# Weight-stationary up projections in the shared and expert feed-forward of a Macaron block

### What is the reference?

```python
B, S, DIM, INTER, E, K, SHARED_INTER = 4, 256, 512, 128, 16, 2, 256
def ffn(x):                                   # x: 1024 x 512
    scores = softmax(x @ router_w + router_b) + router_bias
    # best 2 of 4 groups of experts, then the best K = 2 experts in them
    gate = scatter(scores of the two chosen experts)      # 1024 x 16
    y = 0
    for e in range(E):
        h = silu(x @ ew1[e] + eb1[e]) * (x @ ew2[e] + eb2[e])      # 512 -> 128
        y = y + gate[:, e:e+1] * (h @ ew3[e] + eb3[e])             # 128 -> 512
    z = (silu(x @ sw1 + sb1) * (x @ sw2 + sb2)) @ sw3 + sb3        # 512 -> 256 -> 512
    return y + z
x = x + 0.5 * ffn(layernorm(x))
x = x + attention(layernorm(x))
x = x + 0.5 * ffn(layernorm(x))               # same weights
```

### What was edited?

It does the following.

- The shared expert's up products have the weights stationary (128 x 128 blocks) and the transposed tokens of two tiles moving (256 columns). One "half step" computes 128 of the 256 hidden channels for a pair of tiles, so the hidden values come out transposed and the transposes behind them go. The biases lie along the partitions and are applied by ScalarE's activation and a VectorE instruction with a scalar operand.
- The expert jobs' up products have the weights stationary too (8 blocks of 128 x 128, each with 128 moving columns in place of 4 token blocks with 256 columns). ScalarE copies the job's weights (1024 elements in each partition) into one of two buffers `wj` first. The bias product, `h_turn` and ScalarE's copy of the transposed hidden tile go; a small product with a one-hot matrix fetches the biases of all jobs at once.
- The first half step of the last pair of shared tiles (6 and 7) goes ahead of the jobs in both feed-forwards; the second stays behind them.
- The splitting of the biases into three bf16 parts and their trip through DRAM go. The wait for all experts' weights before the first job becomes one for the groups that the first three jobs need.
- Jobs are run one half step less ahead on TensorE (order turn j+2, up j+1, down j); `LAST` goes from 4 to 5. In the second feed-forward the additions for tiles 0 and 1 come before that of shared tile 6.

```diff
...
-LAST = LEAD - 1
+LAST = LEAD
...
-        b12_dram = nc.dram_tensor("b12_dram", (3, E + 2, 2 * INTER), BF16).ap()
...
-        b12x = sb("b12x", [3, (E + 2) * 2 * INTER], BF16)
+        eb = sb("eb", [E, 2 * INTER])
+        wj = sb("wj", [P, 2, KC, 2 * INTER])
+        shb = sb("shb", [P, 2, SHARED // P])
...
+        hidden = (hT, hh)
...
+            sp.dma_start(shb[:, 0, :], sb1.rearrange("(c p) -> p c", p=P), allow_slow_non_contiguous=True).then_inc(sem("shb_in"), 16)
+            sp.dma_start(shb[:, 1, :], sb2.rearrange("(c p) -> p c", p=P), allow_slow_non_contiguous=True).then_inc(sem("shb_in"), 16)
...
-            sp.dma_start(b12f[0:E, 0:INTER], eb1).then_inc(sem("bias_in"), 16)
-            sp.dma_start(b12f[0:E, INTER:2 * INTER], eb2).then_inc(sem("bias_in"), 16)
-            sp.dma_start(b12f[E:E + 1, :], sb1.rearrange("(a d) -> a d", a=1)).then_inc(sem("bias_in"), 16)
-            sp.dma_start(b12f[E + 1:E + 2, :], sb2.rearrange("(a d) -> a d", a=1)).then_inc(sem("bias_in"), 16)
-
-            sp.wait_ge(sem("bias_split"), 5)
-            sp.dma_start(b12_dram.rearrange("k e f -> e k f"), b12p).then_inc(sem("bias_out"), 16)
+            sp.dma_start(eb[:, 0:INTER], eb1).then_inc(sem("bias_in"), 16)
+            sp.dma_start(eb[:, INTER:], eb2).then_inc(sem("bias_in"), 16)
             experts_in(sp, 0, 1)
-            sp.wait_ge(sem("bias_out"), 16)
-            sp.dma_start(b12x[:], b12_dram.rearrange("k e f -> k (e f)")).then_inc(sem("bias_out"), 16)
...
             for j in range(LEAD):
                 gather(j)
-            for j in range(LEAD, JOBS_LEAST + 2):
+            for j in range(LEAD, JOBS_LEAST + 1):
                 gather(j)
                 scatter_known(j - LEAD)
             for i in range(JOBS_LEAST // 2 + 1, JOBS // 2 + 1):
                 with pool.If_lt(pool.to_reg(i - 1 - AHEAD), pool.to_reg(rest)):
-                    for j in (2 * i, 2 * i + 1):
+                    for j in (2 * i - 1, 2 * i):
                         gather(j)
                         scatter_known(j - LEAD)
             for k in range(LAST):
-                done = pool.to_reg(2 * rest + k + 2)
+                done = pool.to_reg(2 * rest + k + 1)
                 pool.wait_ge(sem("rowl"), f + 1)
                 pool.wait_ge(sem(f"y_sb{f}"), done)
-                par = (k + 1) % 2
+                par = k % 2
...
             def shared_silu(t):
                 act.wait_ge(sem("s_gu"), NT * f + t + 1)
-                act.activation(sg[:, t % 2, :], ps[:, PS_GU + t % 2, 0:SHARED], ACT.Silu).then_inc(sem("s_silu"), 1)
+                if f == 0 and t == 0:
+                    act.wait_ge(sem("shb_in"), 32)
+                act.activation(sg[:, t % 2, :], ps[:, PS_GU + t % 2, 0:SHARED], ACT.Silu, bias=shb[:, 0, t % 2:t % 2 + 1]).then_inc(sem("s_silu"), 1)
             if f == 1:
                 for t in range(EARLY):
             act.wait_ge(sem("lg"), f + 1)
             act.activation(t16[:].rearrange("p t e -> p (t e)"), lg[:].rearrange("p t e -> p (t e)"), ACT.Exp).then_inc(sem("rexp"), 1)
             def shared(first, last):
-                for t in range(first, last + 1):
-                    if t > first:
-                        act.wait_ge(sem("s_ht"), NT * f + t)
-                        act.copy(hT[:, (t - 1) % 2, :], ps[:, PS_HT, SHARED * ((t - 1) % 2):SHARED * ((t - 1) % 2 + 1)]).then_inc(sem("s_hT"), 1)
-                    if t == 4 and first == 0:
+                for t in range(first, last):
+                    if t == 4 + f:
                         for n in range(2):
                             act.wait_ge(sem("gt"), 2 * f + n + 1)
                             act.copy(gateT[:, 4 * n:4 * n + 4, :].rearrange("e t q -> e (t q)"), ps[0:GROWS, PS_XT + n, :]).then_inc(sem("gateT"), 1)
-                    if t < last and not (f == 1 and t < EARLY):
+                    if not (f == 1 and t < EARLY):
                         shared_silu(t)
             shared(0, FIRST)
             def silu(j, par):
                 act.wait_ge(sem(f"gu{f}"), j + 1)
-                act.activation(sg[:, par, 0:INTER], ps[:, PS_GU + par, 0:INTER], ACT.Silu).then_inc(sem(f"silu{f}"), 1)
-
-            def h_copy(j, par):
-                act.wait_ge(sem(f"ht{f}"), j + 1)
-                act.copy(hT[:, par, 0:INTER], ps[:, PS_HT, P * par:P * par + P]).then_inc(sem(f"hT{f}"), 1)
-
-            def body(j, par):
-                silu(j + 1, 1 - par)
-                h_copy(j, par)
-                gather_copy(j + 2, par)
+                act.activation(sg[:, par, 0:INTER], ps[:, PS_GU + par, 0:P], ACT.Silu, bias=ebj[:, 0, ds(j, 1)]).then_inc(sem(f"silu{f}"), 1)
+
+            def weights_copy(j, par, e):
+                if not (type(j) is int and j < 2):
+                    act.wait_ge(sem(f"gu{f}"), j - 1)
+                act.copy(wj[:, par].rearrange("p c f -> p (c f)"), w12[:, ds(e, 1)].rearrange("p a c f -> p (a c f)")).then_inc(sem(f"wj{f}"), 1)
+
+            def expert(j):
+                return act.value_load(jex[0:1, ds(j, 1)], min_val=0, max_val=E - 1)
+
             act.wait_ge(sem("jex"), f + 1)
             rest = act.value_load(jm[:], min_val=JOBS_LEAST // 2 - AHEAD, max_val=JOBS // 2 - AHEAD)
+            first = [expert(j) for j in range(3)]
+            if f == 0:
+
+                act.wait_ge(sem("need"), 1)
+                counts = [act.value_load(need[0:1, g - 1:g], min_val=1, max_val=49) for g in range(1, E // EG)]
+                act.wait_ge(sem("ew_in0"), 48)
+                for g in range(1, E // EG):
+                    act.wait_ge(sem(f"ew_in{g}"), counts[g - 1])
+            weights_copy(0, 0, first[0])
+            weights_copy(1, 1, first[1])
+            act.wait_ge(sem("job_bias"), f + 1)
+            act.copy(ebj[:].rearrange("p n j -> p (n j)"), ps[:, PS_HT, 0:2 * JP]).then_inc(sem("ebj"), 1)
+            shared_silu(FIRST)
             gather_copy(0, 0)
+            gather_copy(1, 1)
+            act.wait_ge(sem("ebj"), f + 1)
             silu(0, 0)
-            gather_copy(1, 1)
-            body(0, 0)
-            body(1, 1)
+            gather_copy(2, 0)
+            weights_copy(2, 0, first[2])
+            if f == 0:
+                for g in range(1, E // EG):
+                    act.wait_ge(sem(f"ew_in{g}"), 49)
             with act.Fori(0, rest + 1) as i:
-                body(2 * i + 2, 0)
-                body(2 * i + 3, 1)
-            h_copy(2 * rest + 4, 0)
-            shared(FIRST, NT)
+                e3 = expert(2 * i + 3)
+                silu(2 * i + 1, 1)
+                gather_copy(2 * i + 3, 1)
+                weights_copy(2 * i + 3, 1, e3)
+                e4 = expert(2 * i + 4)
+                silu(2 * i + 2, 0)
+                gather_copy(2 * i + 4, 0)
+                weights_copy(2 * i + 4, 0, e4)
+            silu(2 * rest + 3, 1)
+            silu(2 * rest + 4, 0)
+            shared(FIRST + 1, NT)
...
             def shared_h(t):
                 dve.wait_ge(sem("s_silu"), NT * f + t + 1)
-                dve.tensor_tensor(hh[:, t % 2, :], ps[:, PS_GU + t % 2, SHARED:], sg[:, t % 2, :], ALU.mult).then_inc(sem("s_h"), 1)
+                if f == 0 and t == 0:
+                    dve.wait_ge(sem("shb_in"), 32)
+                if t >= 4:
+                    dve.wait_ge(sem("s_z"), NT * f + 2 * (t // 2) - 2)
+                dve.scalar_tensor_tensor(out=hidden[t // 2 % 2][:, t % 2, :], in0=ps[:, PS_GU + t % 2, SHARED:],
+                                         scalar=shb[:, 1, t % 2:t % 2 + 1], in1=sg[:, t % 2, :],
+                                         op0=ALU.add, op1=ALU.mult).then_inc(sem("s_h"), 1)
...
+            def jobs_of_experts():
+
+                dve.tensor_scalar(of_job[:], jexf[:], cf[0:E, C_PIDX:C_PIDX + 1], None, ALU.is_equal).then_inc(sem("of_job"), 1)
+
+            def weights_needed():
+
+                link(dve.tensor_tensor(later[:], iota[0:1, EG:E:EG], bc(jexf[0:1, 2:3], [1, E // EG - 1]), ALU.is_le))
+                dve.tensor_scalar(need[:], later[:], 48.0, 1.0, ALU.mult, ALU.add).then_inc(sem("need"), 1)
...
             groups(lambda: None if f == 1 else shared_h(0))
             if f == 0:
                 shared_h(1)
-            shared_x(0)
             experts()
             shared_h(2)
-            shared_x(1)
+            if f == 1:
+                shared_h(3)
             gates()
-            shared_h(3)
-            shared_x(2)
-            slots(lambda: (shared_h(4), shared_x(3)))
-            shared_h(5)
-            shared_x(4)
+            shared_x(0)
+            if f == 0:
+                slots(lambda: (shared_h(3), shared_x(1)))
+                shared_h(4)
+            else:
+                slots(lambda: (shared_h(4), shared_x(1), shared_x(2)))
+                shared_h(5)
             token_list()
+            jobs_of_experts()
+            if f == 0:
+                weights_needed()
+                shared_x(2)
+                shared_h(5)
+            shared_x(3)
```

(240 more changed lines are left out.)

6 lines of the change are left out of this document (2 added, 4 removed).

### What did one profiled run look like?

The page is one execution under the profiler, slowest core; times in us unless marked ns, Lnnn a source line. Parts: engine busy times, 40 slices in busy tenths (PEclk is TensorE's granted clock), DMA queues, the critical chain, the costliest instruction groups (busy, mean ns, idle before and its releaser), DMA issues.

```text
span 498.3 us, 7954 instructions
## 1 busy us (share of the span) xinstructions
PE 438.6 (88%) x2540; PEld 261.6 (52%) x2541; DVE 257.5 (52%) x723; ACT 153.2 (31%) x316; POOL 167.8 (34%) x234
## 2 busy tenths in 40 slices
PE   1899969999998998889998998989989789999990
PEld 1534346676635766556654653436434366667530
DVE  5465712222249965888866866332387403222337
ACT  0511112323211322256643644734221113232210
POOL 1801124555323752344332422520000215555410
PEclk9999989999998999999999999899999969999996
DMA  7999924433369569232221000101200123433377
GB/s 233 321 345 315 307 87 125 151 109 121 109 235 363 147 154 197 57 105 72 68 73 44 25 5 1 68 22 43 86 0 0 43 64 127 148 102 129 106 263 285
DMA packets 48837, 65.50 MB, mean 131 GB/s; under 512 B 6756, under 2 KB 28156, under 8 KB 48762
## 3 DMA queue, kind: packets, MB, share of 16 engines
q1 hardware_dynamic: 40277, 42.61, 27.0%
q0 software_dynamic: 6528, 19.72, 12.5%
q10 hardware_dynamic: 2000, 2.76, 1.9%
HBM read 47.66 MB, written 19.82 MB: 135 GB/s over the span
## 4 chain that ended last, share of the span: by engine, by line
PE 67%; DVE 11%; issue 10%; DMA 6%; ACT 3%; SPq 1%; ACTq 0%; POOLq 0%; POOL 0%; DVEq 0%
PE ps L1397 16%; PE ps L1410 6%; PE ps L1255 6%; PE ps L1566 6%; PE ps L1481 5%; PE ps L1538 4%; PE ps L1383 4%; PE ps L1510 2%; DVE arena L1100 2%; PE ps L1306 2%; PE ps L1395 2%; DMA q_dram<-arena 2%; PE ps L1524 2%; PE ps L1512 2%; PE ps L1548 2%
## 5 line engine op out<-in xcount | busy, mean ns | idle before, releaser
L1397 PE MATMUL ps<-w,arena 128*128 x304 | 80.5, 410 | 0.0
L1100 DVE TENSOR_REDUCE arena<-ps 128x3 f32<-128x384 f32 x128 | 67.1, 550 | 15.4 <-PE ps L1512 14.3
L600 POOL TENSOR_SCALAR_AFFINE_SELECT arena<-arena 128x512 f32<-128x512 f32 x64 | 41.0, 641 | 82.0 <-ACT arena L740 81.7
L740 ACT ACTIVATE arena<-ps 128x768 f32<-128x768 f32 x64 | 51.7, 812 | 49.7 <-PE ps L1526 49.0
L1397 PEld LDWEIGHTS ps<-w,arena 128*128 128x128 f32 x304 | 57.8, 200 | 12.0 <-issue 0.8
L527 POOL DMA_INDIRECT arena<-xn_dram,arena x40 | 39.0, 976 | 71.7 <-issue 45.4
L1255 PE MATMUL ps<-turns,arena 128*128 128x512 f32 x128 | 59.6, 596 | 0.0
L532 POOL DMA_INDIRECT y_dram<-arena x38 | 38.5, 1013 | 49.0 <-DVE arena L1010 45.9
L1004 DVE TENSOR_TENSOR arena<-ps,arena 128x128 f32<-128x128 f32 x38 | 11.1, 292 | 83.5 <-ACT arena L666 48.8
L1010 DVE COPY arena<-ps 128x512 f32<-128x512 f32 x36 | 24.9, 692 | 32.0 <-PE ps L1410 28.4
L666 ACT ACTIVATE arena<-ps 128x128 f32<-128x128 f32 x38 | 10.6, 278 | 97.6 <-PE ps L1397 97.6
(11 more groups left out here) (188 smaller groups left out, 624.5 us busy)
## 6 DMA issues: line engine op xcount, KB each, us to landing
arena<-y_dram SPq DMA_DIRECT2D x16, 512.0 KB, 7.4
arena<-q_dram SPq DMA_DIRECT2D x36, 128.0 KB, 2.7
xn_dram<-arena SPq DMA_DIRECT2D x16, 256.0 KB, 3.1
w<-in_L_ffn_ew_dram SPq DMA_DIRECT2D x4, 1024.0 KB, 9.8
q_dram<-arena SPq DMA_DIRECT2D x16, 192.0 KB, 2.8
x<-_attn_hidden_states_dram SPq DMA_DIRECT2D x4, 512.0 KB, 6.2
out_dram<-x SPq DMA_DIRECT2D x8, 256.0 KB, 3.5
turns<-in_L_ffn_sw_dram ACTq DMA_DIRECT2D x3, 512.0 KB, 6.5
```

The costliest lines, as they stand in the source:

```text
L740: act.activation(pr[:, n % 2, pair, :], ps[:, bank:bank + 2, :].rearrange("p a b -> p (a b)")[:, 0:768], ACT.Exp).then_inc(sem("exp"), 1)
L1100: dve.tensor_reduce(m3[:, h:h + 1, :], ps[:, bank, 0:3 * P].rearrange("p (n k) -> p n k", n=3), AX_X, ALU.max).then_inc(sem("s_max"), 1)
L1397: ins = pe.matmul(o, xgT[:, par, c, :], w12[:, ds(e, 1), c, :], start=False, stop=(c == KC - 1))
```

### What were the times without the change?

| what | us |
|---|---|
| time before, median of three runs (501.08 to 503.02) | 502.72 |
| the profiled execution: time / span of its profile | 500.1 / 498.3 |
| TensorE busy | 438.6 (88% of the span) |
| VectorE / ScalarE / GpSimd busy | 257.5 / 153.2 / 167.8 |
| first feed-forward: TensorE's first job transpose, end of the jobs, first transpose of the attention | 64.44, 137.60, 152.84 |
| second feed-forward: TensorE's first job transpose, end of the jobs, end of shared tile 7 | 396.21, 471.83, 485.63 |
| weight loads into TensorE busy (overlap the products) | 261.6 (52%) |
| mean granted TensorE clock, 380 to 410 us (the first jobs of the second feed-forward) / 410 to 470 us | 0.83 / 1.00 |
| chain that ended last: TensorE / VectorE / DMA / ScalarE | 67% / 11% / 6% / 3% |

### What was predicted before the run?

The prediction took TensorE to bound the kernel where the change acts. Its terms, 15 + 8 + 4.5 - 1 + 2 = 28.5 us saved, gave about 474 to 475 us; it predicted 475 us, range 465 to 489.

### Did it help?

The edit saved 5.8% of the run time.

The kernel after the change takes 473.37 us (median of four runs, 472.99 to 473.82) against 502.87 us before (four runs, 501.08 to 503.24): a ratio of 0.942 with a 95% interval of 0.9396 to 0.9444, or 29.5 us less.

What follows compares the result with a forecast made beforehand.

Steps and rivals of the forecast that it cites:

- The size of the steady gain: Steady job loop: without bias product and hidden transpose a job falls from 3.54 to about 3.15 us, 15 us over 38 jobs.
- The starts of the job stages: First jobs of each feed-forward, with up products at about half speed before, should run faster: 8 us back.
- The step on the gap ahead of the jobs: Ahead of the jobs: half step fills the 2.6 us wait for gathered rows, shared tiles lose instructions; 4.5 us for both.
- Behind the first feed-forward: Behind the first feed-forward's jobs: bound by reading rows back, so nothing is won.
- The attention: Attention after the first feed-forward: may start at a lower clock, minus 1 us.
- The end: Behind the jobs of the second feed-forward: wins about 2 us.
- the four other steps: Ahead of the jobs 4.5 us, behind the first feed-forward nothing, attention minus 1, behind the second feed-forward about 2.
- The rival: Up products: float32 weight loads cannot hide behind 128 columns; job 4.6 us, kernel near 530 us; chance of slower 0.07.

### Why was the prediction right, and where its steps missed?

**Main cause.** A steady job fell from 3.58 us (3.54 and 3.61 in turn) to 3.08 because TensorE, which stands full in this loop, lost two instructions: the product that added the biases and the transpose of the hidden tile. With both put back into the changed kernel, writing to unused PSUM, a job took 3.60 us and the kernel 490.66 us, 18 us more than the 472.3 us estimated for the changed kernel on that chip (0.942 times the 501.35 us of the kernel before); the two job stages alone grew by 18.4 us. That is about six tenths of the whole gain of 29.5 us. The weights as stationary operand are what lets both go: hidden values come out with channels along the partitions, so that a bias is a scalar of each partition and no transpose is needed. As a shape they gain next to nothing: sixteen instructions over 128 columns took 1.78 us, where eight over 256 columns had taken 1.83, and 1.89 with the two instructions put back. ScalarE's copy of a job's weights, estimated at 1 us, took 1.05 and stood beside TensorE's work.

**The size of the steady gain was forecast at 15 us and measured at 18.8.** The forecast took an old job as 3.54 us, and every second one took 3.61. It counted the removed instructions by the distance from their start to the next start, 0.21 and 0.11 us, and left the down product at 0.96 us and the rest as it was. But the down product ahead of the bias product had taken 0.96 or 1.03 us until the next start, and takes 0.86 with the bias product gone. The experiment shows the same on its side: with the two instructions back, those around the bias product took 0.2 us longer in sum. 38 jobs times 0.49 us are 18.8 us.

**The starts of the job stages were forecast at 8 us and measured at 8.4.** Before, the stages took 73.2 and 75.6 us where 19 steady jobs of 3.58 us make 68.0 (the forecast had 67.3, with jobs of 3.54); after, they took 60.9 and 60.8 us where 19 jobs make 58.6. So 5.2 and 7.6 us of overhead became 2.2 in each. The up products of the first job had run at 3.37 and 3.78 us for 1.99, and for three jobs TensorE had waited 0.78 us each until ScalarE had copied the rows that it had just transposed; the new order transposes two jobs ahead, and the first up products took 2.04 us. This part does not hang on the two removed instructions: with them put back, the overhead was 1.6 us. How it divides between the new order, the clock and the earlier gathers was not tested apart; with the half step behind the jobs the stages took 61.2 and 60.8 us, so it does not hang on the half step either.

**The step on the gap ahead of the jobs was wrong in its mechanism.** The prediction held that the half step of tiles 6 and 7 fills a wait of 2.6 us for the first gathered rows, and counted 4.5 us saved ahead of the jobs by this and by the shared tiles' fewer instructions; 3.7 us were measured (2.5 ahead of the first jobs, 0.3 ahead of the second, 0.9 on the two shared tiles whose up products stand right behind the attention). The token list now stands earlier, so the first gather goes out 11.7 us ahead of the first job transpose (50.28 and 61.98 us) where before it went out 3.7 us ahead (60.74 and 64.44). With the half step put back behind the jobs the kernel took 466.11 us, about 6 us less than the 472.3 us estimated with it ahead. In the second feed-forward it costs 2.9 us ahead of the jobs, and what it takes away behind them is time in which nothing waits for TensorE (24.84 us to the end with it ahead, 24.88 behind). In the first it fills a wait of 2.8 us, but one for the experts' weights: the first two gathers had moved all their data 3.7 us before TensorE went on. Another 1.7 us of the gain ahead of the second jobs went to the clock: one down product of a shared tile took 3.24 us for 1.88, and with VectorE's order changed (below), in an execution where this product ran at full speed, that stage was 1.7 us shorter.

**Behind the first feed-forward nothing was forecast and 2.3 us were lost.** The forecast saw that the read-back of the rows sets the time there, and missed a new order of waits: the down product of tile 6 now needs both half steps, and VectorE took the second one's product only behind the first additions, which wait for the rows. TensorE stood for 6.31 us and then took 3.75 us for a product of 1.96. With VectorE's product put first the attention began 14.4 us behind the jobs in place of 17.6 (15.2 before the change), and the kernel took 466.46 us, about 6 us less than the estimated 472.3; 3.2 us of that lie in this stage, and the rest shows in stages that the edit does not touch. The two edits, the half step behind the jobs and this order, were not tried together.

**The attention was forecast to lose 1 us and lost 4.0.** Its program is the same, and it took 199.66 us for 195.67. The granted clock by stretches of 10 us from its first transpose has, beside three lowered stretches before the change (0.83, 0.92, 0.90), four after it (0.90, 0.93, 0.83, 0.66). The columns of the windows view are the stretch, its length, the busy times of TensorE, its weight loads, VectorE, ScalarE and GpSimd, the clock, the DMA share and GB/s; the kernel after:

```profile
180.41:190.41 10.00, 7.14 (x38) 4.85 (x39) 5.45 (x15) 1.10 (x3) 3.04 (x6) 0.90 0.79 162
190.41:200.41 10.00, 9.49 (x58) 6.09 (x56) 6.64 (x16) 1.99 (x5) 2.20 (x5) 0.93 0.26 69
200.41:210.41 10.00, 8.31 (x64) 4.88 (x64) 7.79 (x20) 5.27 (x8) 3.63 (x6) 0.83 0.39 115
...
300.41:310.41 10.00, 8.72 (x70) 3.98 (x68) 3.79 (x12) 5.87 (x9) 3.85 (x6) 0.66 0.09 31
```

The lowered shares come to 3.5 us before (10 us times 0.17, 0.08 and 0.10) and 6.8 us after; the difference of 3.3 us would cover most of the 4.0. But with VectorE's product put first the attention took 197.35 us with lowered stretches of 0.66, 0.83 and 0.83, the same 6.8 us, so the sum alone does not explain the time. That the clock did it is likely and not shown.

**The end was forecast at 2 us and measured at 1.6.** VectorE's additions start at 455.14 us, 7.9 us behind the jobs, held by the rows that are read back; before, they started at 483.39 us, 11.6 us behind the jobs, after the sum for tile 6.

In sum 18.8 + 8.4 + 3.7 - 2.3 - 4.0 + 1.6 = 26.2 us, as the spans have it, against a forecast of 28.5; the medians differ by 29.5. The predicted 475 us lie near the measured 473.37 in part by chance. The mechanism of the steady loop was right and its size 3.8 us too small, and its start was 0.4 us off, while the four other steps gave 6.5 us less than forecast; the two misses went opposite ways.

The rival, that weight loads of new blocks cannot hide behind 128 columns, fell: the loads started 0.12 us apart, beside the products. The 0.2 us between loads seen before was not the load's own pace, since a load lasts about as long in both profiles (200 ns on average before, 192 after).

### What carries over to other kernels?

Choose the stationary operand by what the result's layout makes unnecessary: with channels along the partitions a bias rides on the activation and the next product needs no transpose, and on a full TensorE an instruction that goes can be worth more than the distance between two starts (here 0.52 us for 0.32). Before work is moved into a gap, ask whether another part of the change closes that gap, and what the wait is for; here an earlier token list had closed it in one place, where the moved half step cost 2.9 us, and in the other it filled a wait for weights and left a longer gap behind the jobs. When one product comes to depend on two results, look where the second stands in the other engine's order.

### What did the hardware show beyond expectation?

- The bias product of three rows in bf16, 0.21 us from its start to the next, made the instructions around it 0.2 us longer in each job: 0.52 us a job for it and a transpose of 0.11.
- A bias from a scalar of each partition is nearly free. ScalarE's activation of 128 x 128 took 278 ns before and 367 ns with the bias; VectorE's product took 292 ns before and 351 ns with it. The Trainium skill, "ScalarE: Activation LUTs", section "What ACT_TABLE_LOAD costs", gives 93 ns for each such operand; the trace agrees, with 89.
- Not each wait of TensorE is followed by half speed. Behind a wait of 2.78 us the first up products took 2.02 us (the half step put back behind the jobs), behind a wait of 2.63 us they took 3.37 us (the kernel before, eight instructions over 256 columns in place of sixteen over 128). The mean granted clock from 60 to 70 us was 1.00 in the first and 0.83 in the second.
